# Shared experts begun inside the end of each attention, and one projection for queries and keys with position rows from a table

## The chip, the cores and the metric

The kernel runs on one core of one Trainium2 chip. The metric is the device time of one execution in microseconds, the median of several. A core has TensorE (PE in the profile; its weight loads are listed apart as PEld), VectorE (DVE), ScalarE (ACT), GpSimd (POOL) and SyncE (SP). Each runs its own instructions in order, and they meet through semaphores. Here SP issues nearly all DMAs; GpSimd issues indirect gathers and scatters.

## What is computed

Two transformer layers on `x` of shape (2, 1024, 256), so 2048 tokens of width 256, all float32. Each half layer normalises, computes, and adds to the residual stream.

```python
x = x + attn0(layernorm(x))     # 16 heads of 16, bias slope_h * (k - q), causal, softmax
x = x + ffn0(layernorm(x))      # 2 of 16 experts by gate, plus 2 shared experts, SwiGLU of 176
x = x + attn1(layernorm(x))     # 16 heads of 192 (64 rotary), 4 key/value groups from a latent of 64
x = x + ffn1(layernorm(x))
# ffn: y = sum over chosen e of w_e * (silu(t @ w1_e.T) * (t @ w3_e.T)) @ w2_e.T, plus the shared ones
```

## The kernel before, in words

**Residual and norm.** The residual `X` stays in SBUF as 16 tiles of 128 tokens. Layer norm is done on VectorE: statistics (L875, L878), a chain of twelve tiny operations for the reciprocal root (L881 to L887), and the rows `XN` (L889). TensorE turns them (L1272), and ScalarE copies the result to `XT` (L660).

**Attention 0** has eight steps n, one for each of 4 groups of heads and 2 sequences. A step has 24 slots s of scores, exp and values for its own n (`SLOTS`), and in the same slots it prepares n + 1. What uses the one spare PSUM bank `psX` is set by `X_AT`: `P0` to `P3` are the projections for n + 1 (P0, P1 queries, P2, P3 keys, 512 tokens each, L1374); `S`, `B`, `W` are the softmax sums, their reciprocals spread, and the output rows. After a projection VectorE adds position times a coefficient (`with_positions`, L908, writes `tq`), ScalarE makes the high part (L681) and VectorE the low part (L914) in `QKs`; these become the rows that carry position and slope inside the matmul, beside the 16 features of each head. SP then copies pieces of `QKs` of 32 partitions into `QS` and `KS` (`stack`, 32 DMAs, in the order queries of heads 0 and 1, keys of heads 0 and 1, ...). From slot 7 on, TensorE computes the scores of n + 1 once more to find the row maxima (`max_scores`, L1293, VectorE L921); the negated maxima return to `QS` by a DMA at the end of a step (`neg_rows`), and the next step's first scores wait for it (L1313). `QS` and `KS` have two halves, taken in turn by parity. GpSimd only copies values (`stage`, L545).

**Experts** (`experts`). A unit of work q is `up` (L1472), silu (L720) times gate (L1022), `turn_h` (L1495), `down` (L1508) and an add or scale on VectorE. First all tiles are normalised and turned with the gate logits (L1435) between; then come NSH = 20 shared units beside a long chain on VectorE that sorts tokens to experts (`shared(...)` calls are woven into it by hand, with `invert` L1454 on TensorE), then 48 expert tiles (GpSimd gathers their rows and scatters the results), then NTAIL = 12 shared units. In these VectorE combines (`combine`: two adds of gathered rows `yg`, L1136) and, in layer 0, normalises for attention 1 by fours. SP issues the expert weights only when attention is done, and attention 1's weights when all ups are (`u` at STEPS).

**Attention 1** has eight n of two pairs p of heads with 16 slots each. Sums go through DRAM: VectorE's reciprocals (L1189), a store `rows<-rc` (L485), and a load `NB<-rows` (L488) for GpSimd's normalisation (L614). SP does these in order, one block j of 256 queries after the other. After the last scores there are `turned`, `values` and `out_rows` for j = 1, 2, 3.

## Time and profile before

| what | value |
| --- | --- |
| time of the runs | median 1884.2 us of 3 (1876.94 to 1887.46) |
| profiled execution: time, span | 1882.54 us, 1880.5 us |
| busy share of the span: PE, DVE, ACT, POOL | 90%, 56%, 40%, 30% |
| mean granted TensorE clock | 0.950 of full |
| attention 0, FFN 0, attention 1, FFN 1 end about | 554, 828, 1629, 1880.5 us |

Busy shares are means over stages. A row of the timeline gives start, duration, engine, line, operation, out<-in, how many instructions were merged, and in brackets how long the engine had idled before it and what ended that. A plain float32 matmul appears as two matmul records, a transpose as one. PEclk is the granted clock: 1.00 is 2.4 GHz, 0.50 is 1.2 GHz.

### The profile page before, as it was taken

How to read it: one execution, taken by the hardware profiler on the slowest of the kernel's cores; microseconds unless marked ns; L12 is line 12 of the kernel's file. 1: busy time of each engine (PE TensorE's matmuls, PEld its weight loads, DVE VectorE, ACT ScalarE, POOL GpSimd, SP SyncE). 2: the span in 40 equal slices, each digit the busy share in tenths (PEclk: the TensorE clock that was granted, in tenths of full speed). 3: DMA queues.
4: the chain of work that ended last, by engine and by line, in shares of the span. 5: the costliest groups of instructions: out<-in, count | busy, mean ns of one | idle time of the engine just before them, and what ended most of it. 6: DMA issues, size and time to landing. Idle time of an engine off the chain costs nothing.

```text
span 1880.5 us, 30102 instructions
## 1 busy us (share of the span) xinstructions
PE 1688.7 (90%) x9328; PEld 1135.1 (60%) x9329; DVE 1044.9 (56%) x2121; ACT 743.2 (40%) x1628; POOL 573.1 (30%) x568
## 2 busy tenths in 40 slices
PE   3888889888988899876999998999899999689998
PEld 2544545454547766643666666676676667477666
DVE  7645565556616533465666665666566665464335
ACT  1033334433342133223555554555455555122332
POOL 2000000000000167406454544454445441003771
PEclk9789999999986999987999999999999999779999
DMA  3343134421308023420111121111010110441335
GB/s 110 84 97 84 35 70 89 96 64 34 88 1 253 17 93 97 128 77 0 37 12 18 13 36 14 18 13 36 14 18 12 36 15 12 132 130 46 97 98 162
DMA packets 96774, 117.01 MB, mean 62 GB/s; under 512 B 51534, under 2 KB 78288, under 8 KB 95664
## 3 DMA queue, kind: packets, MB, share of 16 engines
q1 hardware_dynamic: 87440, 90.34, 20.3%
q0 software_dynamic: 9216, 25.18, 4.4%
q8 instruction: 64, 1.05, 0.3%
q14 instruction: 54, 0.44, 0.3%
HBM read 62.65 MB, written 19.01 MB: 43 GB/s over the span
## 4 chain that ended last, share of the span: by engine, by line
PE 64%; DVE 11%; DMA 11%; issue 7%; POOL 3%; SPq 2%; ACT 1%; DVEq 0%; POOLq 0%; ACTq 0%
PE PS L1472 10%; PE PS L1508 7%; DMA rows<-rc 7%; PE PS L1620 6%; PE PS L1645 5%; PE PS L1632 4%; PE PS L1575 4%; PE PS L1293 4%; DVE MXP L921 3%; PE PS L1329 3%; PE PS L1313 3%; PE PS L1595 3%; PE PS L1374 2%; PE PS L1495 2%; PE PS L1353 2%
## 5 line engine op out<-in xcount | busy, mean ns | idle before, releaser
L1173 DVE TENSOR_REDUCE mneg<-PS 128x1 f32<-128x128 f32 (+7 forms) x256 | 192.8, 754 | 220.4 <-PE PS L1623 217.9
L784 ACT ACTIVATE P<-PS,mneg 128x128 f32<-128x128 f32 (+7 forms) x256 | 189.9, 742 | 143.4 <-DVE mneg L1173 140.9
L673 ACT ACTIVATE PT<-PS 128x1024 f32<-128x1024 f32 (+1 forms) x192 | 153.7, 808 | 222.6 <-PE PS L1317 133.4
L921 DVE TENSOR_REDUCE MXP<-PS 128x4 f32<-128x512 f32 x288 | 188.8, 687 | 42.2 <-PE PS L1295 40.5
L1632 PE MATMUL PS<-ident,P 128*128 128x128 f32 x1152 | 179.5, 280 | 14.3 <-ACT P L784 7.0
L563 POOL DMA_INDIRECT xs<-xrows,src_row x96 | 93.2, 971 | 309.3 <-DVE wS L1113 259.4
L1293 PE MATMUL PS<-KS,QS 128*128 128x512 f32 (+3 forms) x384 | 154.4, 457 | 30.1 <-DVE MXP L921 17.7
L1620 PE MATMUL PS<-KH,QH 128*128 128x512 f32 (+3 forms) x384 | 155.0, 458 | 20.6 <-issue 10.2
L720 ACT ACTIVATE sg<-PS 128x176 f32<-128x176 f32 x160 | 50.8, 318 | 299.0 <-PE PS L1472 297.3
L1508 PE MATMUL PS<-W,hT 88*128 (+1 forms) x640 | 168.7, 387 | 0.0
L792 ACT ACTIVATE PT<-PS 128x512 f32<-128x512 f32 (+1 forms) x192 | 104.5, 544 | 107.4 <-PE PS L1632 105.0
L1645 PE MATMUL PS<-PT,CA 128*64 128x256 f32 (+1 forms) x1280 | 143.3, 367 | 1.4 <-DVE PT L1180 0.8
L1632 PEld LDWEIGHTS PS<-ident,P 128*128 128x128 f32 x1152 | 124.5, 142 | 31.1 <-issue 11.3
L1472 PE MATMUL PS<-W,xTs 128*128 x384 | 135.1, 474 | 5.7 <-issue 5.7
L599 POOL TENSOR_TENSOR F<-r,rope 128x512 f32<-128x512 f32 x80 | 110.9, 1386 | 87.6 <-ACT r L770 85.7
L1022 DVE TENSOR_TENSOR hb<-sg,PS 128x176 f32<-128x176 f32 x160 | 53.9, 337 | 150.3 <-ACT sg L720 88.0
L545 POOL COPY VS<-V 128x64 f32 (+1 forms) x64 | 12.7, 251 | 408.6 <-PE PS L1329 382.6
L602 POOL TENSOR_TENSOR F<-F,r 128x512 f32<-128x512 f32 x80 | 103.5, 1294 | 96.9 <-DVE r L1166 95.1
L1313 PE MATMUL PS<-QS,KS 128*128 128x512 f32 (+2 forms) x384 | 119.9, 399 | 13.0 <-DMA QS<-mh 12.8
L1575 PE MATMUL PS<-XT,WQ 128*128 128x512 f32 x256 | 129.3, 629 | 2.5 <-ACT r L770 2.5
L1293 PEld LDWEIGHTS PS<-KS,QS 128*128 128x128 f32 x384 | 78.9, 207 | 74.8 <-DVE MXP L921 59.4
L1508 PEld LDWEIGHTS PS<-W,hT 88*128 88x128 f32 x640 | 111.8, 195 | 9.6
(170 smaller groups left out, 3124.9 us busy)
## 6 DMA issues: line engine op xcount, KB each, us to landing
W<-in_w_dram SPq DMA_DIRECT2D x6, 2816.0 KB
QS<-QKs SPq DMA_DIRECT2D x128, 128.0 KB, 2.4
KS<-QKs SPq DMA_DIRECT2D x128, 128.0 KB, 2.4
yg<-yrows SPq DMA_DIRECT2D x32, 256.0 KB, 4.9
NB<-rows SPq DMA_DIRECT2D x128, 64.0 KB, 3.4
xrows<-XN SPq DMA_DIRECT2D x2, 2048.0 KB, 29.1
wqn<-in_wqn_dram SPq DMA_DIRECT2D x5, 512.0 KB, 3.8
wog<-in_wog_dram SPq DMA_DIRECT2D x5, 512.0 KB, 4.4
```

What stands on the lines that cost most here:

```text
L673: nc.scalar.activation(PT[:, s % 4, :, lo:QC], PS[:, 2 * (s % 2):2 * (s % 2) + 2, lo:QC], ACT.Exp, scale=0.25).then_inc(a0["probs"], 1)
L784: nc.scalar.activation(P1[:, s % 4, 0:unit_width(s)], scored, ACT.Exp, bias=mneg1[:, s % 4:s % 4 + 1], accum_out=sum1[:, j % 2, 2 * h + i: ...
L921: nc.vector.reduce_max(MXP[:, h, 4 * u:4 * u + 4], PS[:, 4 + i % 2, :].rearrange("p (b k) -> p b k", k=P), AXX).then_inc(a0["max_taken"], 1)
L1173: nc.vector.reduce_max(mneg1[:, s % 4:s % 4 + 1], scored, AXX, negate=True).then_inc(a1["maxed"], 1)
L1293: last = nc.tensor.matmul(out, QS[:, par, h, qt * P:(qt + 1) * P], KS[:, par, h, k0 * P:(k0 + blocks) * P], start=True, stop=not diag)
L1313: last = nc.tensor.matmul(PS[:, bank, wide(lo):QC], KS[:, par, h, kt * P:(kt + 1) * P], QS[:, par, h, qc * QC + wide(lo):(qc + 1) * QC], s ...
L1472: last = nc.tensor.matmul(PS[:, b, 0:2 * HID], x[kc], w[kc], start=(kc == 0), stop=(kc == 1))
L1508: last = nc.tensor.matmul(PS[:, 6 + b, 0:D], hT[:, b, half, :], w[half], start=(half == 0), stop=(half == 1))
L1575: last = nc.tensor.matmul(bank, WQ[:, heads + "ab".index(use[1]), kc, :], XT[:, kc, lo:lo + QC], start=(kc == 0), stop=(kc == 1))
L1620: nc.tensor.matmul(PS[:, bank, at:at + width], q[:, p, h, queries], k[:, b, k0:k0 + width], start=start, stop=(q is QL and bank != parts[- ...
L1632: last = nc.tensor.transpose(PS[:, 4 + t % 2, k * P:(k + 1) * P], P1[:, u % 4, (k0 + k) * P:(k0 + k + 1) * P], ident[:])
L1645: last = nc.tensor.matmul(psO[64 * h:64 * h + 64, lo:2 * P], CA[:, b * TB + kt, :], PT1[:, j % 2, h, kt, lo:2 * P], start=(kt == 0), stop= ...
```

## The change

In attention 0, queries and keys of a head share one 32-column block, so two projections (P0, P1) are left. The position rows are no longer computed: a DRAM table `c_rows` holds them in high and low parts, and GpSimd copies five rows for each quarter of `QS` and `KS` (8 DMAs of 5 rows by 16 KB for each n). `stack` copies 16 partitions instead of 32, still 32 DMAs, and starts when both projections are split. ScalarE clears `QS` and `KS` at the start. The sums and the spread become transposes. In the FFNs the shared experts get buffers of their own that no attention uses, and their weights are loaded early. Norm rows of the first 12 tiles are made and 8 of them turned inside the last step (attention 0) or pair (attention 1). Five or six shared units are interleaved with the rest of the attention's output, and before the routing. The shared units before the tiles are 24 and 26 in place of 20, and after them 8 and 6 in place of 12. Attention 1's weights are issued when the expert tiles' ups are done.

```diff
-NTAIL = 12
-NSH = 2 * NT - NTAIL
+FRONT_STEPS = (24, 26)
+BEGUN = (4, 6)
+ROWS_AT = (7, 9, 11, 13)
...
-        X_AT = {-1: "P0", 0: "P1", 1: "P2", 2: "P3", 3: "S1", 5: "B1", 7: "W1a", 9: "W1b", 13: "S0", 15: "B0", 17: "W0a", 19: "W0b"}
+        X_AT = {-1: "P0", 1: "P1", 3: "S1", 5: "B1", 7: "W1a", 9: "W1b", 13: "S0", 15: "B0", 17: "W0a", 19: "W0b"}
...
+            def stack(n, par, kind, at):
+
+                sp.wait_ge(a0["x_used"], x_index(at, "P1", kind) + 1)
+                for h in range(4):
+                    for side, dst, part in ((0, QS, (0, 0, 1, 1)), (1, KS, (0, 1, 0, 1))):
+                        src = QK[32 * h + 16 * side:32 * h + 16 * side + 16]
+                        for quarter in range(4):
+                            sp.dma_start(dst[32 * quarter:32 * quarter + 16, par, h, :].bitcast(F32), src[:, part[quarter], :].bitcast(F32)).then_inc(copied[par][h], 16)
...
+            sp.wait_ge(a0["staged"], 8)
+            shared_weights(moe[0], 0)
...
+                sp.wait_ge(moe[0]["d"], STEPS)
+                shared_weights(moe[1], 1)
...
-            sp.wait_ge(moe[0]["u"], STEPS)
+            sp.wait_ge(moe[0]["u"], FRONT_STEPS[0] + NTILE)
...
+            def positions(g, par):
+
+                for side, dst in ((0, QS), (1, KS)):
+                    for quarter in range(4):
+                        at = 8 * g + 4 * side + quarter
+                        src = A["c_rows"][at] if isinstance(g, int) else A["c_rows"][bass.ds(at, 1)].rearrange("a r n -> (a r) n")
+                        nc.gpsimd.dma_start(dst[32 * quarter + 16:32 * quarter + 21, par, :, :].rearrange("p h t -> p (h t)"), src.bitcast(F32R)).then_inc(rows_in[par], 16)
...
                 stage(2 * k + 2, g, 0)
+                positions(g, 0)
...
+            for par in range(2):
+                for stacked in (QS, KS):
+                    nc.scalar.activation(stacked[:, par].rearrange("p h t -> p (h t)"), ident[:, 0:1].to_broadcast([P, 4 * SEQ]), ACT.Copy, scale=0.0).then_inc(cleared, 1)
...
+                act.wait_ge(a0["x_ready"], x_index(at, f"P{c}", kind) + 1)
+                nc.scalar.activation(QK[:, 0, c * QC:(c + 1) * QC], psX, ACT.Identity, bias=cg[:, par, :]).then_inc(a0["hi_ready"], 1)
...
-                nc.vector.tensor_tensor(coef[:, :, 0], coef[:, :, 0], bqk[:, :, 0], ALU.add).then_inc(coef_ready, 1)
...
+                nc.vector.scalar_tensor_tensor(QK[:, 1, cols], psX, cg[:, par, :], QK[:, 0, cols].bitcast(F32), ALU.add, ALU.subtract).then_inc(a0["x_used"], 1)
...
-                    last = nc.tensor.matmul(psX[:, 4 * t:4 * t + 4], oT[:, t * P:(t + 1) * P], spread[:, 0:P:32], start=True, stop=True)
+                    last = nc.tensor.transpose(psX[:, t * P:(t + 1) * P], oT[:, t * P:(t + 1) * P], ident[:])
...
+            def norm_ahead(s):
+                if s == 10:
+                    norm_stats(range(0, 8))
+                elif s == 11:
+                    norm_scale(range(0, 8))
...
+                        turn_rows(LN[1], i, PS[:, 4 + i % 2, :])
...
+                if layer == 0:      
+                    sums(8, "S1", "end")
+                    up(0, 0, None)
+                    spread_out(8, "B1", "end")
+                    up(1, 1, None)
+                    out_rows(8, "W1a", "end", 3)
+                    turn_rows(ln, 4, PS[:, 3, :])
+                    out_rows(8, "W1b", "end", 3)
+                    turn_rows(ln, 5, PS[:, 3, :])
+                    turn_h(0, 0)
+                    shared(2)
+                    for pair in range(6):
+                        logits(pair)
+                    shared(3)
+                    for i in (6, 7):
+                        turn_rows(ln, i, PS[:, 3, :])
+                    shared(4)
+                    logits(6)
+                    logits(7)
+                else:
+                    turned1(7, 1, 13)
+                    out_rows1(7, 1, psX)
+                    values1(7, 1, 1, *VALUES_AT[16])
...
+                    down(1, 1, None)
+                    out_rows1(7, 3, PS[:, 2, :])
+                    shared(4)
+                    turn_rows(ln, 6, PS[:, 3, :])
+                    shared(5)
+                    turn_rows(ln, 7, PS[:, 3, :])
+                    for pair in range(NT // 2):
+                        logits(pair)
...
+                    shared(BEGIN + 10 + 3 * j)
                     tt(oneR[:, j], rf[:, j, :, None].to_broadcast([P, NT, P]), small[:, None, SMALL - P:].to_broadcast([P, NT, P]), ALU.is_equal)
+                    shared(BEGIN + 11 + 3 * j)
...
-                        behind = max(3 + i * (NTAIL - 2) // NT, 2 * i - NSH + 3)
+                        behind = max(5 + i * (NTAIL - 4) // NT, 2 * i - NSH + 3)
```

Waits inside these lists are left out. `norm_ahead` is VectorE's, in step 7 of attention 0; TensorE turns those rows in its slots 15, 17, 19 and 21. The list after `if layer == 0` is TensorE's. Table rows that fall on partitions 20, 52, 84 and 116 of `QS` are zero; `neg_rows` overwrites 20 and 84, as before.

## Rows read from the trace of the kernel before

**Rows 1.** Timeline of steps 1 and 2 of attention 0 (start us, us, what, [idle before]).
```profile
216.59 1.61 POOL L545 COPY VS<-V 128x64 f32 x8 [58.40 <-PE PS L1329]
...
220.88 0.73 PE L1313 MATMUL PS<-QS,KS 128*128 128x512 f32 x2 [1.59 <-DMA QS<-mh]
...
221.57 1.94 PE L1374 MATMUL PS<-XT,wqk 128*128 128x512 f32 x4
...
227.81 4.97 SPq L414 DMA_DIRECT2D QS<-QKs  x8
...
229.98 0.72 ACT L681 ACTIVATE QKs<-tq,cg 128x512 fp32r<-128x512 f32 x1 [1.41 <-DVE tq L908]
...
232.29 0.74 DVE L914 SCALAR_TENSOR_TENSOR QKs<-tq,cg,QKs 128x512 fp32r<-128x512 f32 x1
...
233.06 4.95 SPq L414 DMA_DIRECT2D KS<-QKs  x8
...
237.36 0.50 PE L1293 MATMUL PS<-KS,QS 128*128 128x512 f32 x1 [0.57 <-DMA KS<-QKs]
```

**Rows 2.** Timeline of the kernel's start, all engines.
```profile
27.68 8.87 POOL L537 TENSOR_TENSOR X<-X,bob 128x4096 f32<-128x4096 f32 x1 [24.86 <-DVE XN L889]
...
27.77 8.80 DVE L862 TENSOR_TENSOR coef<-coef,bqk 128x4 f32<-128x4 f32 x1
...
28.69 3.40 PE L1397 MATMUL PS<-XT,wqk 128*128 128x512 f32 x4
...
47.79 13.98 PE L1406 MATMUL PS<-wv,XT 128*128 128x256 f32 x64
```

**Rows 3.** Timeline around the end of attention 0.
```profile
553.66 0.60 ACT L691 ACTIVATE oT<-PS 128x512 f32<-128x512 f32 x1 [0.55 <-PE PS L1329]
...
584.79 1.73 PE L1435 MATMUL PS<-gw,XT 128*128 128x16 f32 x8
...
590.71 0.42 DVE L1040 TENSOR_REDUCE rt<-PS 128x16 f32<-128x256 f32 x1 [9.91 <-PE PS L1435]
```

**Rows 4.** Busy time of one stretch (us, busy of PE, PEld, DVE, ACT, POOL, PEclk, DMA).
```profile
563.00:594.00 31.00, 23.52 (x103) 21.89 (x103) 18.84 (x79) 6.79 (x11) 0.00 (x0) 0.50 0.88 294
```

**Rows 5.** Timeline of the first routing, to the first expert tile.
```profile
622.82 0.65 PE L1495 MATMUL PS<-ident,hb 128*88 128x128 f32 x2 [4.82 <-DVE hb L1022]
...
637.47 0.20 DVE L1113 COPY wS<-PS 128x48 f32<-128x48 f32 x1
...
652.44 1.35 PE L1472 MATMUL PS<-W,xTs 128*128 x4
```

**Rows 6.** Timeline from the last shared steps of layer 0 into attention 1.
```profile
779.49 1.35 PE L1472 MATMUL PS<-W,XT 128*128 128x352 f32 x4
...
781.76 1.35 PE L1472 MATMUL PS<-W,XT 128*128 128x352 f32 x4
...
790.35 1.68 DVE L1136 TENSOR_TENSOR X<-X,yg 128x256 f32<-128x256 f32 x4 [1.16 <-DMA yg<-yrows]
...
828.12 1.04 PE L1272 MATMUL PS<-ident,XN 128*128 128x128 f32 x8
...
842.51 1.90 PE L1563 MATMUL PS<-XT,wc 128*64 128x512 f32 x4 [0.78 <-issue]
```

**Rows 7.** Timeline around the end of attention 1.
```profile
1612.13 0.59 SPq L485 DMA_DIRECT2D rows<-rc  x1
...
1624.24 0.72 POOL L614 TENSOR_TENSOR oN<-oR,NB 128x256 f32<-128x256 f32 x1 [9.00 <-DMA NB<-rows]
...
1656.47 0.42 DVE L1040 TENSOR_REDUCE rt<-PS 128x16 f32<-128x256 f32 x1 [9.92 <-PE PS L1435]
```

**Rows 8.** Timeline of the kernel's last stretch.
```profile
1845.08 1.35 PE L1472 MATMUL PS<-W,XT 128*128 128x352 f32 x4
...
1876.22 0.88 DVE L1136 TENSOR_TENSOR X<-X,yg 128x256 f32<-128x256 f32 x2
```

**Rows 9.** The page's costliest groups: GpSimd's own DMA issues.
```profile
L563 POOL DMA_INDIRECT xs<-xrows,src_row x96 | 93.2, 971 | 309.3 <-DVE wS L1113 259.4
```

More of the change, by code:

```diff
@@ L82, in tables @@
     masks[:, 1] = np.where(i[:, None] > i[None, :], MASKED, 0)
-    spread = np.zeros((P, P), np.float32)
-    for h in range(4):
-        spread[32 * h + 16, 32 * h:32 * h + 32] = 1
     before = (i[:, None] < i[None, :]).astype(np.float32)
@@ L98, in tables @@
     return {
-        "c_ident": np.eye(P, dtype=np.float32), "c_masks": masks, "c_spread": spread, "c_before": before,
-        "c_pos": t.reshape(1, SEQ), "c_coef": coef, "c_rope": rope, "c_small": small, "c_numbers": numbers,
+        "c_ident": np.eye(P, dtype=np.float32), "c_masks": masks, "c_before": before,
+        "c_rows": rows.reshape(32, 5, 4 * SEQ), "c_rope": rope, "c_small": small, "c_numbers": numbers,
     }
@@ L1035, in shared @@
                         shared_out(q - 2)
-                logits = PS[:, 4, 0:256].rearrange("p (t e) -> p t e", e=16)
+                late = range(12, 16)
+                if layer == 0:
+                    reciprocals(8, "end", "S1")
+                    normalise(8, "end", "B1")
+                    add_out(8, "end", "W1a", 1, 1)
+                    add_out(8, "end", "W1b", 1, 1)
+                    hidden(0, 0)
+                    dve.wait_ge(a0["x_used"], x_index(8, "W1b", "end") + 1)
+                    norm_stats(late)
+                    hidden(1, 1)
+                    norm_scale(late)
+                    norm_rows(ln, late)
+                    shared(2)
+                    shared(3)
+                else:
+                    hidden(0, 0)
+                    hidden(1, 1)
+                    add_out1(7, 2, 1, psX)
+                    shared(2)
+                    add_out1(7, 3, 1, PS[:, 2, :])
+                    dve.wait_ge(a1["o_added"], 32)
+                    norm_stats(late)
+                    shared(3)
+                    norm_scale(late)
+                    norm_rows(ln, late)
+                    shared(4)
+                    shared(5)
+                logits = PS[:, 2, 0:256].rearrange("p (t e) -> p t e", e=16)
                 dve.wait_ge(m["logits"], KC * NT)
@@ L1139, in combine @@
                         layer_norm(next_norm, i // 4, 4)
-                for q in range(COUNT_AT + 8, NSH):
+                for q in range(BEGIN + 17, NSH):
                     shared(q)
@@ L1273, in layer_norm, with turn_rows @@
                     last.then_inc(ln["t"], 1)
+            def turn_rows(ln, i, bank):
+                pe.wait_ge(ln["xn"], 2 * i + 2)
+                for c in range(KC):
+                    for t in range(2):
+                        last = nc.tensor.transpose(bank[:, (2 * c + t) * P:(2 * c + t + 1) * P], XN[:, 2 * i + t, c * P:(c + 1) * P], ident[:])
+                last.then_inc(ln["t"], 1)
             pe.wait_ge(ident_in, 16)
@@ L1391, in _ @@
             pe.wait_ge(a0["w_in"], 16)
-            for i in range(4):
-                side, c = i // 2, i % 2
+            for c in range(2):
                 pe.wait_ge(LN[0]["xt"], 2 * c + 2)
-                free_x(0, f"P{i}", "front")
+                free_x(0, f"P{c}", "front")
                 for kc in range(KC):
-                    last = nc.tensor.matmul(psX, wqk[:, 2 * side + kc, :], XT[:, kc, c * QC:(c + 1) * QC], start=(kc == 0), stop=(kc == 1))
+                    last = nc.tensor.matmul(psX, wqk[:, kc, :], XT[:, kc, c * QC:(c + 1) * QC], start=(kc == 0), stop=(kc == 1))
                 last.then_inc(a0["x_ready"], 1)
@@ L1503, in down @@
                     if g is None:
-                        w = [W2[:, half, 16 + q % 2, :] for half in range(2)]
+                        w = [W2s[:, half, q % 2, :] for half in range(2)]
                     else:
@@ L1512, in experts @@
+                for q in range(5 + layer, NSH):
                     up(q, q % 2, None)
@@ L1588, in out_weights @@
                     last.then_inc(a1["w_ready"], 1)
-                def out_rows(n, j):
-                    pe.wait_ge(a1["normed"], 8 * n + 4 + j + 1)
-                    for t in range(2):
-                        tok = (2 * j + t) * P
-                        for pair in range(2):
-                            last = nc.tensor.matmul(psX[:, t * D:(t + 1) * D], oN1[:, pair, tok:tok + P], WVO[:, pair, :], start=(pair == 0), stop=(pair == 1))
-                    last.then_inc(a1["o_ready"], 1)
                 def free_x(n, p, use, g):
@@ L1677, in pair @@
                             continue
-                        if used is not None:
+                        if kind == 7 and p == 1:
+                            pe.wait_ge(LN[3]["xt"], 4)
+                        elif used is not None:
                             free_x(*used, g)
```

525 lines of the change are left out of this document (301 added, 224 removed).

## The prediction

> **What bounds the kernel now.** I read the page first (busy shares, the 40 slices), then the busy time by stage, then timelines of one step and of each seam. TensorE is busy 90% of the span, so the work between seams is bounded by it; the seams are bounded by something else. In a step of attention 0 TensorE starts the first scores, then four projections one by one, and comes to the first maxima 16.5 us later, where it ends up waiting for the copy of the keys of head 0, which could only start when the last low part was made [rows 1]. At the kernel's start VectorE is held 8.80 us in an operation on 4 elements while GpSimd runs one of 8.87 us, and TensorE begins the values projection at 47.79 us [rows 2]. From the last values of attention 0 to the first routing operation pass 37.05 us [rows 3] in which no expert work is done, at half clock [rows 4]. The routing then takes 47 us on VectorE, with a hole of 4.82 us in TensorE, and the first expert tile follows 15 us behind it [rows 5]. After the tiles, VectorE (combining and normalising) sets the pace into attention 1 [rows 6]. The second attention ends on a chain of small DMAs, and 31.5 us pass from its last normalised block to the routing [rows 7]. The kernel ends with combines and a store [rows 8].
>
> **The start.** The coefficient operations go. Then VectorE's bias copy comes at about 29 us and not at 37.5, P0 (28.69 + 3.40 = 32.1) is split by 0.72 + 0.74 [rows 1, 2] at 33.6, P1 takes 3.4 at the low clock, and the values projection begins at 37.1, not 47.79: -10.7. Two matmuls warmed it before; I give back 1.2, so -9.5. The other bound: if the copy (one element, which no row shows beside GpSimd) is held until 36.5 as the coefficient operation was, P1 begins at 38.9 and the values at 42.3: -5.5. I take -9.5, since the new operations have one SBUF tensor input at most and the held one had two. The rule in the Trainium skill, SBUF — State Buffer, on the shared port pair, is the same: VectorE with two SBUF inputs, or a copy in a two-port mode, and GpSimd exclude each other; by its copy clause the sum would be 4 us less good. ScalarE's four clearings (4096 elements, from 0.72 us for 512 about 14 us together) end near 17.5 us, and only delay copies that TensorE needs from 21 us on: nothing.
>
> **A step of attention 0.** P2 and P3 go, about 2 x 2 us of TensorE with their waits. First scores at 220.88, P1 ends near 224.0 (1.94 and two scores of 0.7 behind it), high part 224.9, low part 225.7. Now `stack` issues: one DMA costs 4.97 / 8 = 0.62 us [rows 1], head 0 needs 8, so 230.7. From the end of the fourth issue for the keys (233.06 + 2.48 = 235.5) to the first maximum at 237.36 were 1.8 us, so head 0 is there at 232.5. TensorE itself arrives about 231: the wait moves to this copy. Gain 237.36 - 232.5 = 4.8, and it is a DMA issue bound; the projections saved beyond that lie under it. For the first step, whose projections run slow, 3.8. Spread and sums of the step's second part are 8 records each before and 4 transposes now: at 0.11 us a record, 0.9 a step. The remaining 39 us of maxima and scores stay. Seven steps: 6 x 4.8 + 3.8 + 7 x 0.9 = 38.9. VectorE loses four operations a step, not on the path.
>
> **The position rows** are 8 more DMAs per step on GpSimd, queued behind `stage`, whose copies end at 216.59 + 1.61 = 218.2 [rows 1]; behind them on its engine is only the next `stage`, 60 us on. GpSimd spends 0.97 us on a gather of 128 rows [rows 9], and here on 5 rows; at 1.25 from issue to issue they are out at 228.2, and need about 2.5 to land: 230.7, against 232.5 where they are needed. So nothing, with 2 us to spare, and any lateness beyond is paid six times (the first two sets are loaded at the start). A direct DMA of this shape from GpSimd is not in the trace. Its bounds: landed by 222 at best (no gain, the copy still binds), and below as the rival. The Trainium skill (DMA: Bandwidth & Descriptors, how many engines) says that a transfer spreads over as many engines as divide its slowest dimension, up to 16; 5 rows take 5. By that rule the rows land as in my sum or slightly later.
>
> **The last step and the seam of layer 0.** Eight norm rows, their turning (4 x 0.45 us, transposes at 1.04 / 8 each [rows 6]) enter step 7: +1.8 on TensorE, and the four sums and spreads there give the same back: 0. After the last values: oT 0.75; sums 0.45; up 1.2; spread 0.45; up 1.2; two output rows 1.5; two turnings 0.9; turn_h 0.25; shared(2) 2.27 (the step between shared units, 781.76 - 779.49 [rows 6]); six gate pairs at 0.87, half the 1.73 at the low clock [rows 3], 5.2; shared(3) 2.27; two turnings with a copy between 1.7; shared(4) 2.27; two gate pairs 1.7. That is 22.1, plus 2 for waits on silu and the table load that it now needs, plus 2 for a clock that may fall in the gate pairs: 26, against 37.05: -11.
>
> **Routing.** VectorE's chain is 46.8 us (590.71 to 637.5) and gets four more shared units (0.34 + 0.42 each: 3), and ScalarE must load its exp table and then silu's again (1.3 on the chain). So 51 from routing to its end. But only three shared units are left behind it instead of seven: TensorE reaches the first tile about 6.5 later instead of 15 (the gathers, issued at +1, land just in time). 51 + 6.5 = 57.5 against 652.44 - 590.71 = 61.7: -4.2, and some of the holes in TensorE close under that. I take -4.5 per layer. The bounds are 0 and the hole plus the slow clock behind it, 8.
>
> **Tail of layer 0.** Before: combining starts 10.9 us after the first tail unit, and the latent projection of the last group starts 63.0 after it [rows 6]. Now combining is placed at the sixth unit: 5 x 2.27 + 1.7 + 0.8 = 13.9. Then VectorE needs 16 combines of 0.88, four norms of 5.5 and two more units (0.8 x 2), with the outs of four units: 14 + 22 + 2.4 = 38.4, end at 52.3. TensorE is free by then, turns the last rows and starts the last latent at 54 to 56, slowly: 1.5. So 63.0 - 55.7 = -7.3. Attention 1's weights no longer come late.
>
> **Attention 1's end.** The chain of stores and loads on SP sets it (rows issued 1612.13, block normalised 1624.24 [rows 7]), so the added norm work (8.5 us of VectorE, 1.8 of TensorE) is covered but for about 1.4, by which the sums before may be late. The last block's rows are then added at about 1630.8 instead of 1629.6; behind it are four tiles' norm and shared units (6.3), two turnings, one unit, and eight gate pairs (7), partly at low clock (+2): 1649.5 against 1656.47: -7. Routing -4.5. Tail: combines start at 5 x 2.27 + 1.9 + 0.4 = 13.7 after 1845.08 and need 16 x 0.88 + 3 x 0.42 = 15.3, end at 1874.1 against 1877.1 [rows 8]; -2.3 with the last store's wait.
>
> **Sum.** -9.5 - 38.9 - 11 - 4.5 - 7.3 - 7 - 4.5 - 2.3 = -85.0. The profiled execution took 1882.54 (span 1880.5), so 1797.5; the median of the runs is 1.7 above it: 1799.2. I say 1800. 0.5% is 9.4 us, about what can be told from no change here.
>
> **Rivals.**
> 1. *The early units give little back.* Moving units ahead of the routing pays only where the seams have holes; if the interleaved units wait on one another (up, silu, gate and turn alternate on three engines) and the clock stays low there, the two seams give 4 and 2 instead of 11 and 7, and the routing 2 instead of 4.5: 1799 + 17 = 1816. For it: half clock in this stretch [rows 4]. Against: 23.5 us of 31 busy at half clock would be 12 at full. If attention 0's steps also gain only 3 instead of 4.8, 1827. Chance 0.20.
> 2. *The position rows are late* (the other side). Rows 16 KB long go through few engines: a stretch that moved 294 GB/s on 16 engines [rows 4] gave 18.4 GB/s each, so 0.9 us a row; all 40 rows through one engine would land at 218.2 + 1.25 + 36 + 2.2 = 257.7, 25 us after they are needed, +150 for six steps: 1950. It decides from 232.5 + 85 / 6 = 246.7 on. Against it: five rows of one DMA on five engines, eight DMAs in a row on the same five, is 7.2 us and hidden. Chance 0.06 slower, 0.03 about even.
> 3. *VectorE's copy is held at the start*: 1803, inside the forecast.
> 4. *TensorE, and not the copy, decides in a step and the seams close fully*: 1775. Chance 0.04.
>
> The forecast, 1780 to 1815, has 0.67. Faster: 0.67 + 0.20 + 0.04 = 0.91; same 0.03; slower 0.06. The range 1778 to 1835 holds the forecast and the first rival.
>
> **What would show it.** Steps of attention 0 of 54.4 us instead of 60; first maxima after `KS<-QK` with a wait of 1 to 2 us; `c_rows` DMAs landed before that; values projection at 37 us; routing 26 us after the last values in layer 0 with a granted clock over 0.8; the hole before `turn_h` gone; the last latent 56 us after the first tail unit. The prediction fails if TensorE waits for `rows_in` in the maxima, or if ScalarE, which now reads the projections first, delays an exp.

## The result and the profile after

| | kernel before | changed kernel |
|---|---|---|
| median (runs) | 1880.57 us (4) | 1854.14 us (4) |
| lowest to highest | 1876.64 to 1887.46 | 1844.89 to 1859.3 |
| profiled execution, its span | 1882.54, 1880.5 | 1853.89, 1852.2 |
| ratio to before, 95% interval | | 0.984, 0.980 to 0.988 |

The change makes the kernel 26 us faster, where 80 were forecast (1800, range 1778 to 1835). The time lies above the range.

I cut both profiled executions at the same ten events; each length is the difference of two starts in a timeline. The kernels of the experiments are cut in the same way further down.

| stretch | before | forecast | changed kernel |
|---|---|---|---|
| start to the first negated maxima (n = 0) | 95.6 | 86.1 | 84.9 |
| to those of n = 7 (seven steps of attention 0) | 421.3 | 382.4 | 431.2 |
| to the last `oT` (step 7) | 36.8 | 36.8 | 39.7 |
| to the first routing operation, layer 0 | 37.1 | 26.1 | 29.6 |
| to the first expert tile, layer 0 | 61.7 | 57.2 | 56.8 |
| to the first scores of attention 1 | 214.3 | 207.0 | 206.0 |
| to the last `rows<-rc` issue (attention 1) | 745.4 | 745.4 | 740.8 |
| to the routing, layer 1 | 44.3 | 37.3 | 46.4 |
| to the first expert tile, layer 1 | 61.1 | 56.6 | 58.4 |
| to the end | 162.9 | 160.6 | 158.4 |

Two lines hold the miss: the seven steps of attention 0 are 49 us longer than forecast, and the second seam (from the last `rows<-rc` issue to the routing of layer 1) 9 us. Start, routing and tails came out within 3 us a line, step 7 and the first seam cost 3 each, and attention 1 took 5 less.

Most of the 49 us stands behind one row of TensorE's waits (waiting line, what it waited for, us in total, times, longest). First the kernel before, then the changed one:

```profile
PE PS L1313 <- DMA QS<-mh: 12.8, 7, 3.7
PE PS L1293 <- DMA KS<-QKs: 6.5, 7, 2.9
```

```profile
PE PS L1432 <- DMA QS<-mh: 41.6, 7, 8.1
PE PS L1412 <- DMA KS<-QK: 14.7, 7, 3.1
```

The scores of a step wait for the rows of negated maxima (`mh`), 4.3 to 8.1 us at the six borders (from one step to the next) at which the table's position rows are fetched. Over these six the row's wait is 37.7 us, against 9.2 in the first run below, which fetches no rows there. One border in the timeline of the changed kernel:

```profile
199.54 1.98 PE L1492 MATMUL PS<-XT,wqk 128*128 128x512 f32 x4 [0.37 <-DVE mneg L983]
200.18 1.16 SPq L422 DMA_DIRECT2D QS<-mh  x2
200.38 2.05 POOL L544 DMA_DIRECT2D QS<-in_c_rows_dram  x4
202.41 2.04 POOL L544 DMA_DIRECT2D KS<-in_c_rows_dram  x4
207.92 1.22 PE L1432 MATMUL PS<-QS,KS 128*128 128x512 f32 x2 [6.39 <-DMA QS<-mh]
215.63 3.53 SPq L416 DMA_DIRECT2D QS<-QK  x4
219.20 2.48 SPq L416 DMA_DIRECT2D KS<-QK  x4
223.64 0.50 PE L1412 MATMUL PS<-KS,QS 128*128 128x512 f32 x1 [2.25 <-DMA KS<-QK]
```

SP and GpSimd issue in the same microsecond. The 2 us of projection that TensorE has in hand there are the same as before:

```profile
217.31 1.98 PE L1374 MATMUL PS<-XT,wqk 128*128 128x512 f32 x4 [0.37 <-DVE mneg L932]
```

The two `mh` transfers took 2.1 and 7.1 us to land in this window (the view of that tile; before, 2.1 to 2.2 in all 16):

```profile
L422 SPq DMA_DIRECT2D QS<-mh x2: 520/556/592, 200.2 to 200.7; - x2
DMA to landing us min/median/max: 2.1/4.6/7.1
```

Behind the wait the granted clock is down. Busy time by stretch, with PEclk ahead of the DMA share; the first is the border, the second the way to the first maximum:

```profile
199.50:208.00 8.50, 2.06 (x5) 0.77 (x5) 1.41 (x4) 0.69 (x1) 4.96 (x13) 0.77 0.31 48
208.00:223.60 15.60, 13.39 (x72) 7.11 (x72) 2.81 (x5) 6.10 (x9) 0.00 (x0) 0.80 0.32 57
```

The record of single packets shows how the position rows travel. I counted the 16,384-byte packets of one border (how long they took, from the first start to the last end, and the most that ran at once):

```
                             packets  took us (min, median, max)  all within  at once
changed kernel, border at 200     40        0.63, 1.22, 2.44         13.4        5
```

Five rows a transfer give five packets, and the next transfer's five start when these end: forty in five lanes. The packets of `mh` (512 bytes, 32 a transfer) show who is held: all 32 of the first ran by 201.57, before any row packet, and 22 of the second's by 202.25; its other ten, two for each of five engines, ran at 203.82 to 205.45, when the second row packet of each lane was ending. TensorE was released at 207.92, 2.5 us later still, when the row packets that ran at 205.45 had ended (207.57). The Trainium skill (DMA: Bandwidth & Descriptors, how many engines) says that a transfer takes as many engines as the largest number up to 16 that divides its slowest dimension, so five here. The five lanes agree; the cursor that by the same section moves on from transfer to transfer on GpSimd's path does not show, since then more than five would run at once.

The start answers to [rows 2]: GpSimd's addition still takes 8.88 us, but VectorE's bias copy beside it took 0.10, was not held, and the values projection began at 36.33 (47.79 before):

```profile
28.10 8.88 POOL L555 TENSOR_TENSOR X<-X,bob 128x4096 f32<-128x4096 f32 x1 [6.50 <-DVE XN L943]
29.00 0.10 DVE L959 COPY cg<-bqk 128x1 f32<-128x1 f32 x1
36.33 13.98 PE L1530 MATMUL PS<-wv,XT 128*128 128x256 f32 x64
```

The second seam answers to [rows 7]. The routing's first operation (`L1138`) comes 46.4 us behind the last `rows<-rc` issue, where 44.3 passed before. `L1572` is TensorE's last product with values, `L1076` the addition of the last block's rows:

```profile
1589.00 0.59 SPq L490 DMA_DIRECT2D rows<-rc  x1
1599.37 3.46 PE L1572 MATMUL PS<-PT,CA 128*64 128x256 f32 x32
1612.17 0.69 DVE L1076 TENSOR_TENSOR X<-X,PS 128x512 f32<-128x512 f32 x1 [2.77 <-PE PS L1549]
1615.14 0.42 PE L1639 MATMUL PS<-ident,hb 128*88 128x128 f32 x2 [1.82 <-DVE hb L1092]
1618.58 1.09 PE L1389 MATMUL PS<-ident,XN 128*128 128x128 f32 x4 [2.16 <-DVE XN L943]
1619.46 2.55 PE L1616 MATMUL PS<-W13s,XT 128*128 128x352 f32 x4
1624.42 10.93 PE L1584 MATMUL PS<-gw,XT 128*128 128x16 f32 x64
1635.39 0.42 DVE L1138 TENSOR_REDUCE rt<-PS 128x16 f32<-128x256 f32 x1 [10.78 <-PE PS L1584]
```

All 64 router products stand behind the last turned rows, after two idle times of TensorE, and take 10.9 us in one piece, while the granted clock is 0.77 up to 1630 and 0.50 from there. The issue is not a fixed point of TensorE's work: before, its last product with values ended 0.3 us behind the issue, here 13.8. Counted from that product the routing comes after 44.1 us before and 32.6 now.

### The profile page after: what moved, and what is told of

The parts are those of the page before. It is cut to its first block, busy times and chain, and to the rows that moved or that the text cites. A ratio compares the mean times of both kernels' runs of the same rounds, so it can differ in the third digit from the quotient of the medians.

```text
span 1852.2 us, 29762 instructions
## 1 busy us (share of the span) xinstructions
PE 1642.5 (89%) x9136; PEld 1099.2 (59%) x9137; DVE 1007.7 (54%) x2099; ACT 748.5 (40%) x1616; POOL 605.3 (33%) x632
## 4 chain that ended last, share of the span: by engine, by line
PE 58%; DMA 16%; DVE 12%; issue 6%; SPq 4%; POOL 3%; ACT 1%; DVEq 0%; POOLq 0%; ACTq 0%
PE PS L1616 10%; DMA rows<-rc 10%; PE PS L1652 7%; PE PS L1823 5%; PE PS L1572 4%; PE PS L1412 4%; PE PS L1559 4%; PE PS L1786 3%; DVE MXP L972 3%; PE PS L1432 3%; PE PS L1448 3%; DMA NB<-rows 3%; PE PS L1549 2%; DMA QS<-mh 2%; PE PS L1639 2%
## 5 line engine op out<-in xcount | busy, mean ns | idle before, releaser
L1823 PE MATMUL PS<-KK,QH 128*128 128x512 f32 (+3 forms) x768 | 223.8, 400 | 20.4 <-issue 12.9
L1412 PE MATMUL PS<-KS,QS 128*128 128x512 f32 (+3 forms) x384 | 158.9, 470 | 38.2 <-DVE MXP L972 17.9
L1823 PEld LDWEIGHTS PS<-KK,QH 128*128 128x128 f32 x768 | 128.2, 191 | 74.6 <-issue 56.5
L1572 PE MATMUL PS<-PT,CA 128*64 128x256 f32 (+1 forms) x1280 | 144.9, 370 | 1.1 <-issue 1.0
L1572 PEld LDWEIGHTS PS<-PT,CA 128*64 128x64 f32 x1280 | 86.8, 139 | 48.4 <-issue 12.9
```

What stands on the lines that cost most here:

```text
L1412: last = nc.tensor.matmul(out, QS[:, par, h, qt * P:(qt + 1) * P], KS[:, par, h, k0 * P:(k0 + blocks) * P], start=True, stop=not diag)
L1572: last = nc.tensor.matmul(psO[64 * h:64 * h + 64, lo:2 * P], CA[:, b * TB + kt, :], PT1[:, j % 2, h, kt, lo:2 * P], start=(kt == 0), stop= ...
L1823: nc.tensor.matmul(PS[:, bank, at:at + width], q[:, p, h, queries], k[:, b, k0:k0 + width], start=start, stop=(q is QL and bank != parts[- ...
```

## The experiments

They ran on three other chips, four at a time in the order in which they were made (rows once to fewer rows; one row each, products early, filled with twelve, both; the rest). The kernel before takes 1897, 1901 and 1900 us there, so ratios to it are compared, not times. Attention 1 up to its last `rows<-rc` issue, in which no kernel here differs, took 758 to 785 us in these profiled executions and 741 in that of the changed kernel above. Beside the ratio I therefore give the step of attention 0 (mean distance of the negated maxima from n = 1 to 7, one profiled execution for each kernel) and, where it matters, the stretches of the table.

**Rows fetched once.**

```diff
                 stage(2 * k + 2, g, 0)
-                positions(g, 0)
...
                 stage(2 * k + 3, g, 1)
-                positions(g, 1)
...
-                    pe.wait_ge(rows_in[par], k_round)
+                    pe.wait_ge(rows_in[par], 128)
```

> Left out: the position rows of head groups 1 to 3 (the six steps of the loop go on with the rows of group 0), so the 48 transfers of position rows inside the loop and nothing else. In the changed kernel TensorE waits for the rows with the negated maxima at each border of the six steps for 6.3 to 8.1 us, and the second of the two transfers of those rows lands after 7.1 us where it took 2.2 before. Theory A, the position rows hold the transfer engines which the negated maxima need, at the same moment: the wait falls under 2 us, the stretch after it keeps its clock, steps go from 62.7 us to 55 or 56 (the step without such rows took 55.0), and the kernel to 1806 to 1815. Rival B, the border is thin by itself, since one projection of 2 us instead of two covers the way to the scores, and TensorE's granted clock falls there whatever is transferred: steps stay above 60 us, the kernel above 1840.

Ratio 0.962 (0.958 to 0.967). This kernel leaves out the rows of groups 1 to 3, so it only prices them. Steps of 54.8 us, and the wait is that of before:

```profile
200.02 0.72 PE L1430 MATMUL PS<-QS,KS 128*128 128x512 f32 x2 [1.54 <-DMA QS<-mh]
204.82 3.19 SPq L416 DMA_DIRECT2D QS<-QK  x4
212.51 0.55 PE L1410 MATMUL PS<-KS,QS 128*128 128x512 f32 x1 [2.07 <-DMA KS<-QK]
```

The seven steps take 385.5 us, against 382.4 forecast. So the working of the step was right but for the rows. These cost 46 us against the profile above; in two more profiled executions with the same attention 0 (the run of the changed kernel again, and the one with the products early) the seven steps take 431.8 and 424.6 us, so 39 to 46. Rival B, a border that is thin by itself, falls.

**Rows behind the negated maxima**, and **rows on SP's queue**.

```diff
+                pool.wait_ge(a0["row1"], 32 * k + 32)
                 stage(2 * k + 2, g, 0)
                 positions(g, 0)
...
+                pool.wait_ge(a0["row0"], 32 * k + 64)
                 stage(2 * k + 3, g, 1)
```

> GpSimd waits for the landing of the negated maxima before it stages the values and issues the position rows; nothing is left out. Theory A: the negated maxima land in 2.2 us again and TensorE waits for them 1.5 to 2 us; the position rows start 3 us later, and TensorE meets them at the first maximum instead, a wait of 0 to 4 us in each step: 1810 to 1832. Rival B (a thin border): above 1840. Rival C, what hurts is that GpSimd issues transfers at all: the wait goes as in A, but the same hurt appears at the stack's transfers of queries and keys, and the kernel stays near 1845.

```diff
+            def positions(g, par):
...
+                        sp.dma_start(dst[32 * quarter + 16 + r0:32 * quarter + 16 + r1, par].rearrange("p h t -> p (h t)").bitcast(F32), rowsr[bass.ds(at, 1), r0:r1]...)
...
+                positions(g, 0)
                 stack(2 * k + 2, 0, 1, 2 * k + 1)
                 neg_rows(2 * k + 2, 0)
```

> The position rows of groups 1 to 3 are issued by SyncE's queue right behind the rows with the negated maxima, from a copy of the table which GpSimd makes once in the first step; the bytes (40 rows of 16 KB a step) stay. Theory A: nothing is ahead of the negated maxima, their landing is 2.2 us, eight issues of 0.55 us are over 5 us later and the stack's own transfers start 10 us after that: 1806 to 1820, with a wait for the position rows at the first maximum if 40 rows need more than 12 us. Rival B: above 1840. Rival C (GpSimd as the issuer hurts): 1806 to 1810.

Ratios 1.002 (1.001 to 1.004) and 0.988 (0.984 to 0.991), so about 1885 and 1857 us on the first chip, both outside what theory A gave. Both lie over 1840 as rival B has it, but not for B's reason. The negated maxima are free in both (waits of 1.4 to 1.7 us), and the first maximum waits instead. One border of the first:

```profile
207.61 0.73 PE L1434 MATMUL PS<-QS,KS 128*128 128x512 f32 x2 [1.43 <-DMA QS<-mh]
209.06 2.05 POOL L544 DMA_DIRECT2D QS<-in_c_rows_dram  x4
212.42 3.82 SPq L416 DMA_DIRECT2D QS<-QK  x4
230.51 0.79 PE L1414 MATMUL PS<-KS,QS 128*128 128x512 f32 x1 [12.47 <-DMA KS<-QK]
```

and of the second, where the eight issues cost SP under 3 us but the same happens:

```profile
207.06 1.49 SPq L437 DMA_DIRECT2D QS<-rowsr  x4
208.64 1.33 SPq L437 DMA_DIRECT2D KS<-rowsr  x4
228.19 0.79 PE L1425 MATMUL PS<-KS,QS 128*128 128x512 f32 x1 [9.08 <-DMA KS<-QK]
```

The packets show it. The forty rows need 16.7 and 16.5 us from the first to the last, and the stack of queries and keys starts while they run; its transfers land after up to 12.2 us in the first kernel's window, where 3.4 was the most in the changed kernel's. So neither the queue nor the issuer is needed for the harm (rival C falls as its only cause): in both runs the small transfers that meet the rows are held.

**Fewer rows, in as many transfers**, and **one row a transfer.**

```diff
-            sides = np.stack([np.stack([-a * t, 1 + 0 * t, -b * t, b + 0 * t, 0 * t]), np.stack([1 + 0 * t, a * t, 1 + 0 * t, t, 1 + 0 * t])])
+            sides = np.stack([np.stack([-a * t, -b * t, b + 0 * t, 1 + 0 * t, 0 * t]), np.stack([1 + 0 * t, 1 + 0 * t, t, a * t, 1 + 0 * t])])
...
+                        r0, r1 = (0, 5) if isinstance(g, int) else ((0, 3), (3, 4))[side]
```

> The five position rows are put in another order, and in the loop only those that change with the heads are fetched: 3 of 5 for the queries, 1 of 5 for the keys, so 16 rows of 16 KB a step instead of 40, still in 8 transfers issued by GpSimd at the same moment as now. Theory A: what is ahead of the negated maxima shrinks with the rows, their wait goes from 6.4 us to 2 to 4, the kernel to 1815 to 1835. Rival C (the issuing by GpSimd hurts, not the bytes): as many transfers, so no change, 1850. Rival B: 1850.

```diff
+                        for r0, r1 in [(0, 5)] if isinstance(g, int) else ([(0, 1), (1, 2), (2, 3)], [(3, 4)])[side]:
                             src = ...
```

> Only the position rows that change with the heads are fetched, each row by a transfer of its own: 16 transfers of 16 KB a step, issued by GpSimd at the same moment as now, nothing left out. The trace shows why fewer rows in the same 8 transfers won little: a transfer of five rows runs on five transfer engines, one 16 KB packet of 0.7 to 2.4 us on each, and the next transfer's packets queue on the same five (40 packets in five lanes, 13.4 us); with three rows there are three lanes, 12 packets, 7.3 us, and the rows of the negated maxima, which go over all engines, still wait for the slowest. Theory A2, few engines with deep queues: one row by itself is cut over all sixteen, no packet of 16 KB is left, the wait for the negated maxima falls to 2 us, the first maximum waits 1.5 to 3 us as in the run without rows, steps take 54.5 to 56 us, and the ratio to the kernel before is 0.960 to 0.969. Rival C, it is GpSimd's issuing that hurts: twice as many issues, 8.3 us of them, so a wait of 6 us or more and a ratio above 0.985.

Fewer rows: 0.986 (0.981 to 0.991), no gain that can be told from the changed kernel, waits of 4.0 to 7.6 us, `mh` landing after 6.9 us. Theory A's 1815 to 1835 is missed; that is what rivals B and C forecast here, but the run without rows speaks against B, and the next one, with twice as many issues, against C. One row a transfer: **0.966** (0.964 to 0.969), steps of 55.8 us. The two fetch the same 16 rows a step from the same moment on. The keys' four are single rows in both; only the shape of the queries' transfers, and with it the number of issues, differs. The first line counts those of the queries, the second all 16:

```
                             packets  bytes   took us (min, median, max)  all within  at once
fewer rows, queries               12   16384        0.89, 1.28, 2.93          7.3         3
one row a transfer               256    1024        0.06, 0.06, 0.31          7.5         9
```

Its border, with twice the issues on GpSimd:

```profile
193.32 1.15 SPq L422 DMA_DIRECT2D QS<-mh  x2
193.52 5.74 POOL L545 DMA_DIRECT2D QS<-in_c_rows_dram  x12
196.59 0.73 PE L1433 MATMUL PS<-QS,KS 128*128 128x512 f32 x2 [1.92 <-DMA QS<-mh]
199.25 1.92 POOL L545 DMA_DIRECT2D KS<-in_c_rows_dram  x4
203.10 3.52 SPq L416 DMA_DIRECT2D QS<-QK  x4
```

and the landings of `mh` in it:

```profile
DMA to landing us min/median/max: 2.1/2.3/2.6
```

That three lanes hold `mh` as long as five do says that neither the bytes nor the number of lanes sets that wait, and my theory of deep queues falls in this form. Nor does each small packet let just one long packet of 1.2 to 2.4 us pass, which the landings alone would allow. At the border at 200 both packets of the held `mh` transfer ran together, behind the second row packet of each lane, not one behind each. In the run with the rows behind the negated maxima, the eight stack transfers of head 0 are 128 packets and could all have started by 219.9; 88 had, 11 for each transfer. So of the 40 for the five engines with the rows none had run, by this count, though the first was due at 213.6. The last landed at 230.39, 3.4 us behind the end of the last row packet (227.03). So what came early in the rows waited for two of them, what came late for nearly all. What sets this order on an engine stays open. The Trainium skill (DMA: Bandwidth & Descriptors, SWDGE vs HWDGE vs iDMA) says that a transfer engine goes round between the queues that the two paths feed; the landing of `mh` can be read so, but the 40 packets of the stack that did not run beside GpSimd's for 6 us disagree, and the rows on SP's queue, where both are of one path, held the stack as well. Of one row the Trainium skill's rule (DMA: Bandwidth & Descriptors, how many engines) makes sixteen engines, because the slowest dimension larger than one is then the 4096 elements; the 1024-byte packets, a sixteenth of a row, agree.

**The wait filled with work.** Products nobody reads, in front of the scores of the six steps, in the changed kernel.

```diff
                     if s == 0:
+                        if not isinstance(n, int):
+                            for i in range(7):      # 12 in the first of the two
+                                nc.tensor.matmul(PS[:, 4 + i % 2, :], wqk[:, 0, :], XT[:, 0, 0:QC], start=True, stop=True)
                         pe.wait_ge(a0[f"row{b}"], k_here)
```

> Twelve projections more, of which nobody reads the product, stand in front of the scores of each of the six steps, in the place where TensorE waits 4.3 to 8.1 us for the negated maxima (some 5.9 us at full clock); the output stays. Nothing of the waits changes, only the engine isn't idle in them. If the clock that falls behind each wait (0.80 in the 15.6 us after it) is a part of the loss, the way from the scores to the first maximum shortens by about 2 us a step and 12 in all: ratio 0.977 to 0.979. If it is the wait alone: 0.984 or a little more.

> The run with filled waits once more, with seven projections instead of twelve: a projection of one 128x512 block turned out to be two products of 0.44 us, so twelve took 10.5 us where 5.9 were meant, and the scores of a step began 3.9 us late; the steps were no longer for it (62.7 us), with 12.0 us from the scores to the first maximum at full clock where the changed kernel takes 14.3. Seven take 6.1 us, as long as the wait. If the clock is worth these 2.3 us a step: steps of 60 to 60.7 us and a ratio to the kernel before of 0.976 to 0.980. If it is worth nothing, the ratio is that of the changed kernel on this chip (the run e11_changed_again).

> The changed kernel itself, unaltered, beside the others on this chip: 0.984 as in its own comparison; steps of 62.7 us, 41 us of waits for the negated maxima.

Twelve: 0.991 (0.987 to 0.995). Seven: 0.983 (0.978 to 0.987). The changed kernel itself, third: 0.989 (0.985 to 0.993), where 0.984 was expected. Neither filled run reached the ratio that was expected if the clock counts, and the intervals overlap, so the ratios leave it unclear. The steps do too: 61.4 us with seven, 62.7 unaltered in two profiles, but 61.5 in the run with the products early, whose attention 0 is unaltered as well. Only the stretch behind the wait is clear. One border each, from the scores to the first maximum, first unaltered and then with seven:

```profile
208.60:222.40 13.80, 11.95 (x73) 6.65 (x73) 2.81 (x5) 5.99 (x9) 0.00 (x0) 0.88 0.37 62
```

```profile
210.10:222.90 12.80, 10.43 (x72) 5.80 (x72) 2.81 (x5) 5.88 (x9) 0.00 (x0) 1.00 0.41 70
```

In the mean of the six borders this stretch takes 14.2 to 14.4 us at a clock of 0.84 to 0.86 in the three unaltered profiles, and at full clock 12.5 with seven and 12.0 with twelve. So the clock that falls behind each wait costs 1.7 to 2.4 us there, about as expected, of which the step with seven kept 0 to 1.3. The 7.9 us between a step of the unaltered kernel (62.7) and one without the rows (54.8) are: from the negated maxima to the scores 5.0 (8.6 against 3.5), from the scores to the first maximum 2.5 (14.3 against 11.8), the rest of the step 0.4 (39.9 against 39.4).

**Router products earlier in the second seam**, alone, with the rows one by one, and in another place (waits are left out of these cuts).

```diff
                     shared(4)
+                    for pair in range(6):
+                        logits(pair)
                     turn_rows(ln, 6, PS[:, 3, :])
...
-                    for pair in range(NT // 2):
-                        logits(pair)
+                    logits(6)
+                    logits(7)
```

> The second routing: 48 of the 64 router products, which now stand behind the last turned rows and take 10.9 us together at half clock (granted 0.5 to 0.67), move in front of the last two turnings, where TensorE idles 1.8 and 2.2 us for VectorE's norm. Theory D, these products are why the second seam gave nothing back: the first maximum of the logits comes 8 to 10 us earlier than the 1635.39 us of now (46.4 us behind the last issue of the sums' reciprocals), and the end with it: ratio 0.978 to 0.980. Rival: the norm and the low clock set that moment, the products only move: under 3 us, ratio 0.982 to 0.985.

> The rows one by one as in e5_one_row_each and the router's products as in e6_logits_early, together. The two places are 1,100 us apart and should add: 0.953 to 0.963. If one of them gives its gain back later (the gathers of the second experts, the last sums), it is the better of the two alone.

```diff
-                    out_rows1(7, 3, PS[:, 2, :])
+                    out_rows1(7, 3, PS[:, 3, :])
+                    for pair in range(6):
+                        logits(pair)
                     shared(4)
                     turn_rows(ln, 6, PS[:, 3, :])
...
-                    for pair in range(NT // 2):
-                        logits(pair)
+                    logits(6)
+                    logits(7)
```

> The rows one by one, and the router's products of the first twelve row blocks of the second layer right behind the last output projection (whose target bank is another one now), ahead of the fourth shared unit: in the version of e8_both they began after two holes of 1.8 and 2.2 us, at half clock, and took 10.2 us. In this place they fill the time in which VectorE norms the last rows, at 0.13 us each. Theory D (these products in the wrong place hold the second seam): the routing starts 33 to 36 us behind the last issue of the reciprocals (38.7 in e8_both, 46.4 in the changed kernel), ratio 0.955 to 0.959. Rival (clock and norm set it, wherever the products stand): 38 us or more, 0.960 and up.

| kernel | ratio (95%) | rows issue to routing | last values product to routing | routing to the tile |
|---|---|---|---|---|
| changed (two profiles) | 0.984, 0.989 | 46.4, 45.8 | 32.6, 32.6 | 58.4, 56.9 |
| products early | 0.985 (0.982 to 0.989) | 41.7 | 29.3 | 55.6 |
| one row a transfer | 0.966 (0.964 to 0.969) | 40.2 | 32.3 | 57.6 |
| both | **0.9605** (0.958 to 0.963) | 38.7 | 30.4 | 55.6 |
| rows, products right behind the last projection | 0.9625 (0.959 to 0.966) | 34.6 | 27.5 | 55.6 |

The last kernel's rows, which answer to those of the changed kernel:

```profile
1570.76 0.59 SPq L490 DMA_DIRECT2D rows<-rc  x1
1587.69 7.69 PE L1585 MATMUL PS<-gw,XT 128*128 128x16 f32 x48
1603.43 1.92 PE L1585 MATMUL PS<-gw,XT 128*128 128x16 f32 x16
1605.38 0.42 DVE L1139 TENSOR_REDUCE rt<-PS 128x16 f32<-128x256 f32 x1 [1.77 <-PE PS L1585]
```

The routing comes 34.6 us behind the issue instead of 46.4, within the 33 to 36 of theory D, but 6.7 of these 11.8 us are not the products': the issue came later in TensorE's work (with the rows alone, and the products where the change has them, the same stretch was 40.2). From the last product with values the nine profiles with the products in that place and the units begun early give 32.3 to 32.6 us, and the three others 27.5 to 30.4. So the place is worth 2 to 5 us, less than the 8 to 10 that theory D gave. In time it does not show: products early alone are 0.985, the upper end of the rival's range, with 0.984 and 0.989 for the changed kernel on other chips; and 0.9625 for the last kernel lies in the rival's range too (0.960 and up), where theory D gave 0.955 to 0.959. "Both" is 0.0055 under the rows alone on the same chip, with intervals that do not touch, and the last two can't be told apart. They beat the kernel before and the changed one; "both" is the fastest measured, 74 us under before at the first chip's 1880.6.

**No unit begun early** (on the kernel with one row a transfer; the norm of the first blocks stays early).

```diff
-BEGUN = (4, 6)
+BEGUN = (0, 0)
...
-                    up(0, 0, None)
                     spread_out(8, "B1", "end")
-                    up(1, 1, None)
                     out_rows(8, "W1a", "end", 3)
```

> The kernel with rows one by one (0.966), in which no unit of the shared experts is begun inside the end of an attention: the five (first layer) and six (second layer) early units stand behind the router's products, as in the kernel before, while the norm of the first blocks stays early. My prediction counts the early units as filling TensorE's idle time at both ends: taken out, 11 units of 2.27 us are to be done later, some of which the routing hides: 10 to 20 us longer, a ratio of 0.971 to 0.977. Rival, the early units give little back, since VectorE's norm and the waits for the sums' reciprocals set the ends: less than 5 us, 0.966 to 0.968.

0.973 (0.969 to 0.976) against 0.966 on another chip: 13 us longer, as forecast in sum. By stretch it is uneven:

| | before | none begun | one row each (units begun) |
|---|---|---|---|
| last `oT` to routing, layer 0 | 37.1 | 24.4 | 31.2 |
| routing to tile, layer 0 | 61.7 | 64.4 | 55.1 |
| rows issue to routing, layer 1 | 44.3 | 38.9 | 40.2 |
| routing to tile, layer 1 | 61.1 | 68.8 | 57.6 |

In layer 0 the five early units give back 2.5 us (88.8 to 86.3), in layer 1 the six give 9.9 (107.7 to 97.8). Without them the two stretches are 10 us shorter than before in layer 0 and 2.3 longer in layer 1 (98.8 and 105.4 before). That is not the early norm alone: 4 and 6 shared units more stand before the tiles than before, and no run takes these apart.

## Why the prediction was wrong

**The step that failed: "The position rows ... So nothing, with 2 us to spare".** I priced the eight transfers only by when they are needed themselves, at the first maximum. What I did not ask is who else uses those transfer engines while they run. The rows of negated maxima go in the same microsecond, and TensorE waits for them with nothing but 2 us of projection in between; the wait went from 1.5 us to 4.3 to 8.1, because the second transfer landed after 5.0 to 8.8 us instead of 2.2. The rival about late rows even had the picture, "eight DMAs in a row on the same five, is 7.2 us and hidden", and drew only the rows' own lateness from it. It also took 0.9 us a row; they took 1.2 in the median and up to 2.4, 13.4 us in all. The price is 39 to 46 us: steps of 61.5 to 62.7 us instead of 54.8 without the rows. The border's cover was the same as before (one projection, 2 us, in front of the scores), so rival B of the experiments had a wrong premise.

The 2 us to spare were not there either. The last rows landed 16.1 to 18.7 us behind the negated maxima; in the run without rows the first maximum comes 15.1 to 16.0 behind them. In the changed kernel the rows were in time (215.60 for a first maximum at 223.64) only because the step was already late.

Point by point:
- **Start**, -9.5 forecast, -10.7 measured. Right; the copy was not held, as rival 3 would have had it.
- **Step of attention 0**: 54.4 us forecast, 54.8 in the run without the rows, and the wait at the first maximum is for `KS<-QK`, 1.4 us in the mean, as said. Right, given the rows.
- **Position rows**, 0 forecast, +39 to +46: above. The sign of the failure named at the end ("if TensorE waits for `rows_in` in the maxima") was in the wrong place; it waits in the scores.
- **Step 7**, 0 forecast, +2.9. The forecast was that the transposes pay for the turned rows; in the other profiles with this step it took 37.7 to 40.1 us, against 36.8 before, and the cause is not shown.
- **Seam of layer 0**, -11 forecast, -7.5 measured, and **routing**, -4.5 forecast, -4.9 measured. The forecast's 26 us held 9.5 of unit work (two ups, one `turn_h`, three shared units), so without it some 16.6. The run without early units has 24.4, and the units add 5 to 7. So the term that was too small is the rest of the seam, norm and waits, and not the units.
- **Tail of layer 0**, -7.3 forecast, -8.3 measured. Right.
- **Second seam**, -7 forecast, +2.1 measured, 9.1 us off. Of these, 5.2 lie before the last block's rows are added: I had the chain of stores and loads on SP set that moment, 18.7 us behind the last issue, and it came at 23.9, since TensorE had 13.8 us of its own work to its last product with values behind the issue (0.3 before). In the three runs with early units where that was 7.1 to 8.3 us the rows are added after 17.8 to 18.4. The other 3.8 lie behind it: I priced "eight gate pairs (7), partly at low clock (+2)"; all 64 products took 10.9 us in one piece at a clock of 0.77 and then 0.50, behind 4 us in which TensorE was idle for VectorE. Attention 1 up to the issue was 4.6 us shorter on the other side, so the two stretches together gave -2.5.
- **Routing and tail of layer 1**, -6.8 forecast, -7.2 measured. The sum is right by luck: the parts were -4.5 and -2.3 in the forecast, -2.7 and -4.5 in the trace.
- **Rival 1**, the early units give little back, was half right: in layer 0 they give 2.5 us, in layer 1 9.9.

With the rows one by one and the products early the kernel reaches 0.9605, -74 us; by its profile, what the forecast of -85 still lacks is mostly step 7 (3.0 us), the first seam (3.5), and steps of 55.6 us instead of 54.4.

## What to carry to other kernels

A transfer that is in time for its own reader can still cost more than its own lateness: ask which small, urgent transfer is issued while it runs. Look at the number of partitions of a transfer: in this kernel five partitions with 16 KB each were five long packets, one after the other on the same few engines, and one partition alone was cut into sixteen short ones. Before moving a transfer out of the way, shorten its packets; moved 3 us later it met the next urgent transfer and the kernel took 25 to 34 us more (1.002 against 0.989 and 0.984). And when a stretch is cut at an event of another engine, look where the bounding engine stands at that moment.

## What the runs showed that I had not expected

- A 16,384-byte packet into one partition took 0.63 to 2.44 us with five at once, a 1,024-byte packet 0.06 in the median.
- Fetching 40% of the rows with the same shape of transfer changed the wait for `mh` not at all (6.2 us against 6.4 at the same border).
- GpSimd spends 0.52 us on a direct transfer (2.05 / 4), less than the 0.97 us of a gather [rows 9] that I had put in its place; SP spends 0.37 (1.49 / 4) where it spent 0.62 on a stack transfer.
- The granted clock also fell while TensorE had hardly a gap. In the last kernel above the 48 router products (128x128 weights against 16 columns) began at 1587.69 at the full clock, and it was at half before they ended, with TensorE and its weight loads busy throughout; in the 17.7 us before, TensorE was busy 98% at full clock. The DMA share rose from 0.07 to 1.03 over the same stretch, and no run separates the two. Busy time by stretch:

```profile
1587.70:1590.00 2.30, 2.30 (x23) 2.30 (x21) 2.07 (x5) 0.00 (x0) 0.00 (x0) 1.00 0.57 147
1590.00:1592.00 2.00, 2.00 (x13) 2.00 (x14) 1.79 (x12) 0.00 (x0) 0.00 (x0) 0.63 0.86 360
1592.00:1595.30 3.30, 3.30 (x17) 3.30 (x17) 2.53 (x12) 0.00 (x0) 0.00 (x0) 0.50 1.03 435
```
